# Retiming the bodies of a token tower: wider spread of the selection, earlier hand-over to the front, output addition in a stage of its own

## The chip, the cores and the metric

The kernel runs on one core of a Trainium2 chip. The metric is the device time of one execution in microseconds (us); lower is better. The median of three runs stands for the kernel, and one further execution was profiled.

## What is computed

The input is a batch of 8 sequences of 512 tokens. Each goes through a token embedding with a neighbour sum, one head of causal attention, and a product-key memory whose rows are themselves attended over causally. All arithmetic is float32 in the reference, and the dimension is 64.

```python
h = tok(x, mask, rel)                        # embed + (mask*rel) @ nbr, w1, layernorm, silu, w2
h = h + attn(layernorm(h))                   # 1 head, 512 x 512, causal
x = layernorm(h)
scores, idx = top16(q0 . keys0), top16(q1 . keys1)          # 8 heads, 64 keys a side
final, ind = top16(all 256 sums)             # softmax of the 16 scores
k = sum_k final * keys_table[ind];  v = sum_k final * values_table[ind]
sim = softmax(causal(q @ k.T));  out = (sim @ v) @ Wo       # 8 heads of 64
return h + out
```

## The kernel before

Work on each of the 8 sequences (batches) is cut into five strands, and every engine plays all of them in one order.

- **front** (b): token part, first attention and the scores `sim` of batch b. TensorE, VectorE and ScalarE take turns on it in 71 named stages (`FRONT`).
- **top** (b): the selection, on VectorE above all: for each of 4 tiles of 128 tokens the top 16 of 16 lanes, the candidates, the top 16 of those, then either one-hot matrices (`hots`, lines 1159 and 1161, heads 0 to 3) or indices and weights (lines 1167 to 1180, heads 4 to 7). A tile has 29 stages (`TOP`).
- **dense**: heads 0 to 3. The whole table of 4 heads passes through TensorE in 128 chunks of 128 rows for each batch. For a chunk, line 679 makes a log weight in a bank L, ScalarE takes its exponential (line 874), line 694 makes a second product in another L bank, VectorE masks with it (`dprob`, line 1191), and line 690 multiplies rows and weights into the bank `acc`. The tiles for it come through DRAM: SyncE writes `stage` to `split` (lines 377 and 381) and reads it back (line 393).
- **gather**: heads 4 to 7. An item is one tile and one head: GpSimd issues 16 indirect DMAs (line 484) into one of 3 `rows` slots, ScalarE scales them (`turned`, line 898), VectorE sums (`kvo`, line 1202), SyncE stores. A batch has 16 items, 128 in all. GpSimd may start item G only when ScalarE has scaled item G-3 (`pool.wait_ge(scaled, G - SLOTS + 1)`).
- **back** (b): the last attention of batch b in 4 pairs of heads, each pair in 4 slots, each slot in 4 stages: scores, maximum (line 1027), exponential (line 729), reciprocal (line 1031), then one slot later scaling, transposes and the product with the values (line 652). After a pair's last slot TensorE makes the product with `wo` into a bank X (line 638, the use `out`), and VectorE adds it to the output (line 1039).

Time is cut into bodies c = -2 to 8. Body c holds dense of batch c, top of batch c+1, front of batch c+2, back of batch c-1, the last 8 gather items of batch c in its first half and the first 8 of batch c+1 in its second. `body_order` gives every stage of a strand an even place in an interval of the body from 0 to 1, sorts them, and the sorted list `ORDER` is what every engine walks through. An engine executes in that order and waits by semaphore, so a strand's place in the list decides what it queues behind. No scheduler changes it. Dense has the interval 0 to 1, top 0 to `TOP_TO`, back 0 to `BACK_TO`, front `FRONT_AT` to 1, in bodies 1 to 5. Body 0 has no back and spreads front over all of it, body 6 has no front and spreads back over all of it, body 7 has neither top nor front, and body 8 holds the last part of back.

Seven banks of PSUM are given out from `ORDER` too. The strands other than dense share the ring X0, X1: each use of X takes the bank of the use two before it, and TensorE waits until that bank was read (`wait_room`).

Of the kernel before, what the change touches and what calls it, by code (L numbers as in the profile page):

```python
# [15 lines left out]
NT = T // P  # L16
# [20 lines left out]
HOTS = 2  # L37
OUTS = 2
LEAD = 8
FRONT_AT = 0.54  # L40
BACK_TO = 0.54
TOP_TO = 0.93
LAST_BACK_AT = 0.51
BEATS = 6

# [1 line left out]
       "cmax", "cat", "cdrop", "cnext", "clast", "worth", "hots0", "hots1", "hots2", "hots3", "eq0", "idx0", "eq1", "idx1", "wgt"]  # L47
STAIR_AT = {"hots1": 0, "hots2": 1, "hots3": 2, "eq0": 3}
SLOT_STAGES = 4


def attention_stages(slots):
    return SLOT_STAGES * (slots + 1) + 1


FRONT = (["mask0", "mask1", "rel0", "rel1", "rel2", "rel3", "emb", "nbr", "h", "mean0", "rstd0", "scale0", "gate", "gated", "silu", "tok",
          "mean1", "rstd1", "scale1", "ln1", "comp", "qA", "qB", "kA", "kB", "v"]
         + [f"a{j}" for j in range(attention_stages(NT))]
         + ["att", "mean2", "rstd2", "scale2", "ln2"] + [f"qpk{m}" for m in range(4)]
         + [f"sim{t}{s}" for t in range(NT) for s in range(2)])  # L60
# [8 lines left out]
def back_stages(b, part):  # L69
    return ["load", "soon", "q0", "k0"] + [f"a{j}" for j in range(attention_stages(NT * len(PARTS[b, part])))]  # L70


def attention_uses(key, j, slots, heads):

    n, r = divmod(j, SLOT_STAGES)
    if r == 0 and n < slots:
# [41 lines left out]
def even(key, k, lo, hi, rank):  # L118

    return [(lo + (hi - lo) * (j + 0.5) / k, rank, key) for j in range(k)]  # L120


def body_order(c):
# [6 lines left out]
    if 0 <= c + 2 < NB:  # L130
        line += even(("front", c + 2), len(FRONT), FRONT_AT if c > 0 else 0.0, 1.0, 3)
    if 0 <= c + 1 < NB:
        line += even(("top", c + 1), NT * len(TOP), 0.0, TOP_TO, 4)
    if 0 <= c - 1 < NB - 1:
        line += even(("back", c - 1, 0), len(back_stages(c - 1, 0)), 0.0, BACK_TO if c < NB - 2 else 1.0 if c < NB - 1 else LAST_BACK_AT, 2)
    if c == NB - 1:
# [77 lines left out]
def tower(nc, d, out):  # L214
    ctx = ExitStack()
    with ctx:
# [123 lines left out]
        def seq(b, part, n):  # L340
            return PAIR_AT[b, part, n][0]
# [14 lines left out]
        def _(sp):  # L356
# [51 lines left out]
            def back(b, part):  # L408
                load_pair(b, part, 0)
                for _ in range(4):  # L410
                    yield 0
                pairs = len(PARTS[b, part])
                for j in range(attention_stages(NT * pairs)):
                    n, r = divmod(j, SLOT_STAGES)
                    if r == 0 and n % NT == 1 and n // NT + 1 < pairs:
                        load_pair(b, part, n // NT + 1)
                    if j == attention_stages(NT * pairs) - 1 and (b, part + 1) not in PARTS:
                        sp.wait_ge(y_ready, b + 1)
                        sp.dma_start(out[b, :, :].rearrange("(t p) n -> p t n", p=P), y[:, :, :]).then_inc(y_out, 16)
                    yield 0  # L420
# [67 lines left out]
        def _(pe):  # L488
# [17 lines left out]
            def front(b):  # L506
# [50 lines left out]
                for j in range(attention_stages(NT)):  # L557
                    yield from s.to(f"a{j}")
                    n, r = divmod(j, SLOT_STAGES)
                    if r == 0 and n < NT:  # L560
# [41 lines left out]
            def back(b, part):  # L602
# [19 lines left out]
                for j in range(attention_stages(N)):  # L622
                    n, r = divmod(j, SLOT_STAGES)
                    if r == 0 and n < N:
# [87 lines left out]
        def _(act):  # L712
# [25 lines left out]
            def front(b):  # L738
# [23 lines left out]
                for j in range(attention_stages(NT)):  # L762
                    yield from s.to(f"a{j}")
                    n, r = divmod(j, SLOT_STAGES)
                    m = n - 1
# [144 lines left out]
        def _(dve):  # L910
# [20 lines left out]
            def grid(*use):  # L931
                return at.bank(*use)[:, 0:NT * D].rearrange("p (t n) -> p t n", n=D)
# [83 lines left out]
            def back(b, part):  # L1016
                key, pairs = ("back", b, part), len(PARTS[b, part])
                base = NT * seq(b, part, 0)
                for _ in range(4):
                    yield 0  # L1020
                N = NT * pairs
                for j in range(attention_stages(N)):
                    n, r = divmod(j, SLOT_STAGES)
                    if r == 1 and n < N:
                        at.wait_full(dve, *key, "S", n, 0)
                        at.wait_full(dve, *key, "S", n, 1)
                        V.tensor_reduce(negmax[:, n % 2, :], both[:, :, 0:(n % NT + 1) * P], AX.X, ALU.max, negate=True).then_inc(back_max, 1)  # L1027
                    if r == 3 and n < N:
                        at.wait_free(dve, *key, "S", n, 0)
                        at.wait_free(dve, *key, "S", n, 1)  # L1030
                        V.reciprocal(pinv[:, n % 2, :], psum[:, n % 2, :]).then_inc(back_inverse, 1)
                    m = n - 2
                    if r == 0 and m >= 0 and m % NT == NT - 1:
                        use = (*key, "out", m // NT)
                        so_far = tok[:, b % 3, :, :] if m < NT and part == 0 else y[:, :, :]
                        if m < NT and part == 0 and b:
                            dve.wait_ge(y_out, 16 * b)
                        at.wait_full(dve, *use)
                        V.tensor_tensor(y[:, :, :], grid(*use), so_far, ALU.add).then_inc(at.free(*use), 1)
                        at.wait_free(dve, *use)  # L1040
                        if m == N - 1 and (b, part + 1) not in PARTS:
                            dve.sem_inc(y_ready, 1)
                    yield 0
# [168 lines left out]
            n = mark(V.tensor_copy(spread[:, :, :].rearrange("p k n -> p (k n)"), w["spread"]))  # L1212
            wait(n)
            play(front=front, top=top, back=back, dense=dense, gather=gather)


# [61 lines left out]
```

## Time and profile before

| | us |
|---|---|
| median of 3 runs | 3121.96 (3114.97 to 3124.42) |
| the profiled execution | 3128.84 |
| its span, from first to last instruction | 3126.7 |
| busy VectorE / TensorE / GpSimd / ScalarE | 2572 / 2398 / 2092 / 1978 |

The profile shows one execution. "Busy" leaves out waiting and the time in which a DMA is being issued, so GpSimd's share understates how full its queue is. "Idle before, releaser" tells how long an engine stood before an instruction, and whose signal came last. Bodies can be found in the trace by VectorE's 1024 `dprob` instructions: the 128 of a batch are one body. They begin at 335.5, 676.3, 1050.0, 1410.6, 1772.4, 2134.2, 2496.1 and 2811.5 us from the span's start, and the last stands at 3084.2.

### The profile page before, as it was taken

How to read it: one execution, taken by the hardware profiler on the slowest of the kernel's cores; microseconds unless marked ns; L12 is line 12 of the kernel's file. 1: busy time of each engine (PE TensorE's matmuls, PEld its weight loads, DVE VectorE, ACT ScalarE, POOL GpSimd, SP SyncE). 2: the span in 40 equal slices, each digit the busy share in tenths (PEclk: the TensorE clock that was granted, in tenths of full speed). 3: DMA queues.
4: the chain of work that ended last, by engine and by line, in shares of the span. 5: the costliest groups of instructions: out<-in, count | busy, mean ns of one | idle time of the engine just before them, and what ended most of it. 6: DMA issues, size and time to landing. Idle time of an engine off the chain costs nothing.

```text
span 3126.7 us, 44368 instructions
## 1 busy us (share of the span) xinstructions
PE 2398.2 (77%) x10655; PEld 1214.6 (39%) x10848; DVE 2572.4 (82%) x9185; ACT 1978.2 (63%) x5169; POOL 2092.2 (67%) x2084
## 2 busy tenths in 40 slices
PE   4544477787878887788878888778877877788897
PEld 2323233344433444344433444334443433344444
DVE  2799599978889798989989889897989899985442
ACT  1234455667756776567765677567765676778764
POOL 1177777777777777677766777677776777777400
PEclk7655789999999999899999999899998999999998
DMA  2022434443443443344443443334433444444331
GB/s 67 30 62 62 119 98 120 119 122 114 117 123 111 132 124 99 110 113 135 116 121 102 122 119 109 112 108 132 126 103 86 120 125 121 123 125 134 107 95 35
DMA packets 440337, 337.48 MB, mean 108 GB/s; under 512 B 184401, under 2 KB 402193, under 8 KB 440081
## 3 DMA queue, kind: packets, MB, share of 16 engines
q1 hardware_dynamic: 372176, 197.46, 22.1%
q0 software_dynamic: 66560, 136.45, 15.7%
q8 instruction: 91, 1.49, 0.2%
q14 instruction: 166, 1.35, 0.1%
q10 hardware_dynamic: 1344, 0.72, 0.1%
HBM read 299.84 MB, written 34.60 MB: 107 GB/s over the span
## 4 chain that ended last, share of the span: by engine, by line
PE 28%; DVE 26%; POOL 22%; issue 14%; ACT 9%; DMA 1%; SPq 0%; DVEq 0%; ACTq 0%; POOLq 0%; another core or an unknown queue 0%
POOL rows L484 22%; PE acc L690 10%; DVE dprob L1191 5%; ACT turned L898 3%; PE L L679 3%; DVE kvo L1202 3%; DVE besti L1059 2%; PE L L694 2%; PE X L494 2%; DVE bestf L1171 2%; DVE hots L1159 2%; ACT dprob L874 2%; PE S L501 2%; PE X L652 2%; DVE sim L1064 1%
## 5 line engine op out<-in xcount | busy, mean ns | idle before, releaser
L484 POOL DMA_INDIRECT rows<-in_table,idx x2048 | 2061.4, 1007 | 813.3 <-issue 612.1
L690 PE MATMUL acc<-dprob,block_rows 128*128 128x512 f32 x2048 | 1116.2, 631 | 63.4 <-DVE dprob L1191 36.1
L1191 DVE SCALAR_TENSOR_TENSOR dprob<-L,dprob 128x512 f32<-128x512 f32 x1024 | 698.3, 683 | 276.9 <-PE L L694 134.0
L874 ACT ACTIVATE dprob<-L 128x512 f32<-128x512 f32 x1024 | 616.0, 602 | 357.2 <-PE L L679 290.2
L898 ACT ACTIVATE turned<-rows,wgt 128x128 f32<-128x128 f32 x2048 | 706.6, 497 | 57.5 <-DMA rows<-in_table,idx 39.9
L679 PE MATMUL L<-tile,spread 128*128 128x512 bf16 x896 | 359.1, 401 | 256.9 <-DVE dprob L1191 254.4
L690 PEld LDWEIGHTS acc<-dprob,block_rows 128*128 128x128 f32 x2048 | 409.0, 203 | 95.2 <-issue 46.2
L694 PE MATMUL L<-tile,spread 128*128 128x512 bf16 x959 | 384.2, 401 | 37.6 <-ACT dprob L874 27.7
L679 PEld LDWEIGHTS L<-tile,spread 128*128 128x128 bf16 x1024 | 103.6, 101 | 557.5 <-DVE dprob L1191 301.0
L1202 DVE TENSOR_REDUCE kvo<-turned 128x128 f32<-128x2048 f32 x128 | 291.6, 2278 | 28.2 <-ACT turned L898 28.0
L717 ACT ACTIVATE wide<-X 128x512 f32<-128x512 f32 (+3 forms) x352 | 165.1, 469 | 151.1 <-PE X L494 122.4
L668 PE MATMUL X<-ident,hots 128*128 128x128 bf16 x2048 | 164.9, 239 | 94.9 <-DVE hots L1161 82.0
L694 PEld LDWEIGHTS L<-tile,spread 128*128 128x128 bf16 x1024 | 103.9, 102 | 316.0 <-issue 240.9
L668 PEld LDWEIGHTS X<-ident,hots 128*128 128x128 bf16 x2048 | 151.2, 151 | 159.8 <-DVE hots L1161 131.9
L1059 DVE FIND_INDEX8 besti<-best,sim 128x8 uint32<-128x64 f32 x1024 | 201.7, 218 | 0.0
L729 ACT ACTIVATE prob<-S,negmax 128x128 f32<-128x128 f32 (+3 forms) x288 | 148.3, 523 | 35.2 <-DVE negmax L1027 27.6
L1161 DVE TENSOR_TENSOR hots<-hots,worth 128x2048 bf16<-128x2048 bf16 x128 | 156.8, 1225 | 4.4
L652 PE MATMUL X<-wide,kvp 128*64 128x128 f32 x1280 | 109.0, 303 | 62.0 <-issue 36.0
L1159 DVE TENSOR_TENSOR hots<-key_at,best 128x2048 bf16<-128x2048 bf16 x128 | 155.6, 1216 | 0.1
L736 ACT ACTIVATE prob<-prob,pinv 128x128 f32<-128x128 f32 (+3 forms) x288 | 146.4, 555 | 8.9 <-DVE pinv L1004 4.6
L494 PE MATMUL X<-ident,prob 128*128 128x128 f32 x720 | 131.3, 284 | 15.4 <-ACT prob L736 14.0
L501 PE MATMUL S<-kP,qP 64*128 64x128 f32 (+3 forms) x576 | 138.7, 505 | 2.4 <-ACT prob L729 1.1
(143 smaller groups left out, 2940.5 us busy)
## 6 DMA issues: line engine op xcount, KB each, us to landing
block_rows<-in_dense SPq DMA_DIRECT2D x256, 256.0 KB
tile<-split SPq DMA_DIRECT2D x1024, 64.0 KB
rows<-in_table,idx POOLq DMA_INDIRECT x2048
kvp<-kept SPq DMA_DIRECT2D x32, 512.0 KB
split<-stage SPq DMA_DIRECT2D x32, 384.0 KB
rel<-in_rel SPq DMA_DIRECT2D x8, 1024.0 KB, 6.3
kept<-kvo SPq DMA_DIRECT2D x128, 64.0 KB
kept<-dkv SPq DMA_DIRECT2D x64, 128.0 KB
```

The lines of the kernel that those rows point to most:

```text
L484: pool.indirect_dma_start(rows[:, G % SLOTS, s, :], None, d["table"], bass.IndirectOffsetOnAxis(idx[b % 2][:, t, k:k + 1], 0)).then_inc(ro ...
L501: mm(at.bank(*key, "S", n, a)[:, 0:m], q[a * D:(a + 1) * D, i * P:m], k[a * D:(a + 1) * D, 0:m], start=True, stop=False)
L668: last = mm(at.bank(*key, "stair", hd)[:, 0:P], hots[hd % HOTS][:, :, a], ident16[:, :], start=(a == 0), stop=(a == TOPK - 1))
L679: mm(at.bank("L", n)[:, :], spread[:, n % 2, :], tile[:, u % TILES, :], start=True, stop=True).then_inc(at.full("L", n), 1)
L690: mm(acc[:, :], block_rows[:, k % RING, j, :], dprob[v % 3][:, :], start=(v % NCHUNK == 0), stop=(v % NCHUNK == NCHUNK - 1)).then_inc(bloc ...
L694: mm(at.bank("D", n)[:, :], spread[:, 2 + n % 2, :], tile[:, n // 2 % TILES, :], start=True, stop=True).then_inc(at.full("D", n), 1)
L874: fn(dprob[n % 3][:, :], at.bank("L", n)[:, :], ACT.Exp).then_inc(at.free("L", n), 1)
L898: last = fn(turned[:, G % TURNED, :, s], rows[:, G % SLOTS, s, :], ACT.Copy, scale=wgt[b % 2][:, t, h * TOPK + s:h * TOPK + s + 1])
L1059: m[r] = mark(V.max_index(inds(r)[:, lo:lo + 8], vals(r)[:, lo:lo + 8], src(r)))
L1159: done(V.tensor_tensor(hots4, key_at[:, :, :].unsqueeze(1).to_broadcast([P, 2, NK, TOPK]), best16[:, :, hd, :].unsqueeze(2).to_broadcast([ ...
L1191: V.scalar_tensor_tensor(mine[:, :], at.bank("D", v)[:, :], float(TOPK) + 0.5, mine[:, :], ALU.is_gt, ALU.mult).then_inc(at.free("D", v), 1)
L1202: V.tensor_reduce(kvo[:, G % OUTS, :], turned[:, G % TURNED, :, :], AX.X, ALU.add).then_inc(summed, 1)
```

## The change

Four constants, and one stage. The selection is spread over 0 to 0.97 of a body instead of 0 to 0.93. Back ends at 0.52 instead of 0.54, and front begins there. VectorE's addition of a pair's output moves from stage 0 of the slot (where TensorE makes the product that it reads) to stage 1, behind that slot's maximum. The number of attention stages grows by one, so that the last addition has a place: back has 74 stages instead of 73, and front 72 instead of 71. The intervals of body 7 (`LAST_BACK_AT`) stay.

```diff
-FRONT_AT = 0.54
-BACK_TO = 0.54
-TOP_TO = 0.93
+FRONT_AT = 0.52
+BACK_TO = 0.52
+TOP_TO = 0.97
 LAST_BACK_AT = 0.51
...
+OUT_AT = 1
...
 def attention_stages(slots):
-    return SLOT_STAGES * (slots + 1) + 1
+    return SLOT_STAGES * (slots + 1) + 1 + OUT_AT
...
-                    if r == 0 and m >= 0 and m % NT == NT - 1:
+                    if r == OUT_AT and m >= 0 and m % NT == NT - 1:
                         use = (*key, "out", m // NT)
```

What that does to the instruction order, by the two places which are spoken of below. The first is VectorE at the end of body 4, where it selects for batch 5; `hot`, `bestf`, `idx` and `wgt` belong to the selection, `kvo` to gather, and the last `dprob` rows of the body are followed by `best<-sim` of the next one. Before:

```order
L1170 TENSOR_TENSOR hot<-hot,candi 128x1728
L1171 TENSOR_REDUCE bestf<-hot 128x32
L1173 TENSOR_TENSOR idx<-bestf,head_base 128x32
L1202 TENSOR_REDUCE kvo<-turned 128x128
L1191 SCALAR_TENSOR_TENSOR dprob<-L,dprob 128x512
L1177 TENSOR_REDUCE fsum<-fin 128x8
L1178 RECIPROCAL fsum<-fsum 128x8
L1179 COPY inv<-fsum 128x4
L1180 TENSOR_TENSOR wgt<-fin,fsum 128x64
L1191 SCALAR_TENSOR_TENSOR dprob<-L,dprob 128x512 x7
L1202 TENSOR_REDUCE kvo<-turned 128x128
L1191 SCALAR_TENSOR_TENSOR dprob<-L,dprob 128x512 x3
```

Now (one line is added above, so line numbers are one higher):

```order
L1192 SCALAR_TENSOR_TENSOR dprob<-L,dprob 128x512
L1168 TENSOR_TENSOR hot<-finx,iota 128x1728
L1192 SCALAR_TENSOR_TENSOR dprob<-L,dprob 128x512 x2
L1171 TENSOR_TENSOR hot<-hot,candi 128x1728
L1172 TENSOR_REDUCE bestf<-hot 128x32
L1174 TENSOR_TENSOR idx<-bestf,head_base 128x32
L1192 SCALAR_TENSOR_TENSOR dprob<-L,dprob 128x512
L1178 TENSOR_REDUCE fsum<-fin 128x8
L1179 RECIPROCAL fsum<-fsum 128x8
L1180 COPY inv<-fsum 128x4
L1181 TENSOR_TENSOR wgt<-fin,fsum 128x64
L1192 SCALAR_TENSOR_TENSOR dprob<-L,dprob 128x512 x2
```

Before, ten `dprob` follow the selection's last instruction with only one `kvo` among them; now five do (the next rows are one `kvo` and three more `dprob`). One more group of `hot`, `bestf` and `idx` stands right ahead of the rows shown as now.

The second place is the last output addition of back in body 4 (`gate<-X`), on VectorE. Before:

```order
L1191 SCALAR_TENSOR_TENSOR dprob<-L,dprob 128x512
L1069 MAX best<-sim 128x8 x8
L1191 SCALAR_TENSOR_TENSOR dprob<-L,dprob 128x512
L1039 TENSOR_TENSOR gate<-X,gate 128x256
L1059 MAX_INDEX besti<-best,sim 128x8 x8
```

Now:

```order
L1192 SCALAR_TENSOR_TENSOR dprob<-L,dprob 128x512
L1060 MAX_INDEX besti<-best,sim 128x8 x8
L1192 SCALAR_TENSOR_TENSOR dprob<-L,dprob 128x512
L1060 MAX_INDEX besti<-best,sim 128x8 x8
L1040 TENSOR_TENSOR gate<-X,gate 128x256
```

The addition now has one group of the selection more between itself and the `dprob` that stood right ahead of it. On TensorE at the third output of the same body the uses of X that follow the product with `wo` stand like this now:

```order
L639 MATMUL X<-wo,oT 128x64 x4
L680 MATMUL L<-tile,spread 128x512
L691 MATMUL acc<-dprob,block_rows 128x512
L695 MATMUL L<-tile,spread 128x512
L495 MATMUL X<-ident,prob 128x128
L680 MATMUL L<-tile,spread 128x512
L691 MATMUL acc<-dprob,block_rows 128x512
L695 MATMUL L<-tile,spread 128x512
L495 MATMUL X<-ident,prob 128x128
```

The second `X<-ident,prob` takes the bank that the addition frees. In `ORDER` the addition stood 4 to 13 places ahead of the use that takes its bank back, over the 12 outputs of back in batches 3, 5 and 6; now it stands 1 to 11 ahead.

## Rows read from the trace of the kernel before

**Rows 1.** Waits by who waited for whom (us, times, longest), whole span, GpSimd.

```profile
POOL rows L484 <- ACT turned L898: 93.7, 43, 6.7
```

**Rows 2.** Line 484: its instructions (ns min/median/max, first and last start).

```profile
L484 POOL DMA_INDIRECT rows<-in_table,idx x2048: 939/947/3086, 145.7 to 2941.9; - x187
```

**Rows 3.** Bodies 0, 4, 6, 7: us, then busy PE, PEld, DVE, ACT, POOL; granted clock.

```profile
335.50:676.30 340.80, 254.60 (x943) 117.10 (x960) 303.42 (x1108) 196.62 (x489) 261.35 (x260) 0.90 0.42 116
...
1772.40:2134.20 361.80, 294.22 (x1331) 148.92 (x1357) 320.02 (x1147) 245.88 (x647) 263.25 (x261) 0.93 0.41 116
...
2496.10:2811.50 315.40, 250.93 (x1171) 122.32 (x1193) 296.92 (x1089) 227.03 (x598) 241.91 (x242) 0.97 0.43 123
2811.50:3084.20 272.70, 250.33 (x1188) 124.96 (x1209) 132.55 (x198) 201.36 (x540) 99.34 (x106) 0.99 0.37 105
```

**Rows 4.** Waits of GpSimd in body 4 (1772.4 to 2134.2).

```profile
POOL rows L484 <- ACT turned L898: 22.2, 10, 6.6
```

**Rows 5.** Waits in body 0: GpSimd for its own issue, ScalarE for gathered rows.

```profile
POOL rows L484 <- issue: 78.0, 256, 0.3
...
ACT turned L898 <- DMA rows<-in_table,idx: 20.6, 4, 11.1
```

**Rows 6.** Waits of GpSimd in body 7, and all that it waits for there.

```profile
POOL rows L484 <- issue: 32.3, 106, 0.3
```

**Rows 7.** Line 484 alone: stretches of 16 items each (us, GpSimd busy).

```profile
704.00:1046.20 342.20, 256.46 (x256) 0.94 0.41 115
1768.20:2130.00 361.80, 259.47 (x256) 0.93 0.41 116
```

**Rows 8.** Body 4 in three stretches, all engines.

```profile
1772.40:1948.60 176.20, 146.47 (x748) 75.04 (x763) 162.80 (x624) 135.83 (x374) 133.25 (x133) 0.96 0.42 120
1948.60:2111.70 163.10, 125.30 (x509) 61.44 (x517) 146.78 (x505) 93.86 (x236) 112.99 (x110) 0.90 0.38 109
2111.70:2134.20 22.50, 22.45 (x77) 12.44 (x78) 10.44 (x22) 16.19 (x38) 17.00 (x19) 1.00 0.46 132
```

**Rows 9.** VectorE in order of time, end of body 4 (start, us, idle before).

```profile
2101.73 1.04 DVE L1167 TENSOR_TENSOR hot<-finx,iota 128x1728 uint16<-128x1728 bf16 x1
...
2105.32 1.05 DVE L1170 TENSOR_TENSOR hot<-hot,candi 128x1728 uint16<-128x1728 uint16 x1
2106.40 1.95 DVE L1171 TENSOR_REDUCE bestf<-hot 128x32 f32<-128x1728 uint16 x1
2108.39 0.19 DVE L1173 TENSOR_TENSOR idx<-bestf,head_base 128x32 uint32<-128x32 f32 x1
...
2118.30 0.69 DVE L1191 SCALAR_TENSOR_TENSOR dprob<-L,dprob 128x512 f32<-128x512 f32 x1 [1.76 <-PE L L694]
2121.62 0.69 DVE L1191 SCALAR_TENSOR_TENSOR dprob<-L,dprob 128x512 f32<-128x512 f32 x1 [2.63 <-ACT dprob L874]
```

**Rows 10.** Waits of VectorE in body 4, line 1039.

```profile
DVE gate L1039 <- PE X L638: 5.2, 3, 2.5
```

**Rows 11.** Waits of TensorE for VectorE in body 4, the two longest.

```profile
PE L L679 <- DVE dprob L1191: 29.2, 19, 4.5
...
PE X L494 <- DVE rel L954: 5.4, 1, 5.4
```

**Rows 12.** VectorE's groups by line in body 4: busy us, mean ns.

```profile
L1027 DVE TENSOR_REDUCE negmax<-S 128x2 f32<-128x256 f32 (+3 forms) x16 | 13.0, 812 | 0.0
```

**Rows 13.** SyncE's queue in order of time, end of body 4.

```profile
2095.54 0.37 SPq L381 DMA_DIRECT2D split<-stage  x1
...
2111.22 1.09 SPq L393 DMA_DIRECT2D tile<-split  x2
```

**Rows 14.** The page, DMA issues: KB each, median us to landing.

```profile
rel<-in_rel SPq DMA_DIRECT2D x8, 1024.0 KB, 6.3
```

**Rows 15.** All engines in order of time, a gather beside a pair of `hots`.

```profile
1905.89 1.22 DVE L1159 TENSOR_TENSOR hots<-key_at,best 128x2048 bf16<-128x2048 bf16 x1
...
1906.49 1.44 POOL L484 DMA_INDIRECT rows<-in_table,idx  x1 [0.30 <-issue]
```

## The prediction

> **What bounds the kernel now.** I read the end first. In body 7 VectorE is busy 132.55 of 272.70 us and GpSimd issues its gathers without one wait for another engine [rows 3, 6]. The last gather starts at 2941.9 [rows 2]; the rest of the span, 3126.7 - 2942.9 = 184 us, is the last attention, which needs the last item and which the change leaves where it is. So the end is GpSimd's last gather plus 184 us. GpSimd's first gather starts at 145.7 [rows 2], and between the two the only time in which it is not issuing is its wait for ScalarE to free a slot: 93.7 us in 43 waits [rows 1]. Every gather has 0.30 us ahead of it anyway (78.0 us over 256 [rows 5]), so 93.7 - 43 x 0.30 = 81 us of this is real standing. **The span can shrink only by what that 81 us loses**, as long as the last stretches stay bound by GpSimd.
>
> Then where the standing arises. In body 0 there is none: ScalarE waits 20.6 us for gathered rows instead [rows 5], and 340.80 us is GpSimd's own pace. Two stretches of 16 items give that pace: 342.20 us where it hardly stands, and 361.80 us, less 22.2 - 10 x 0.30 = 19.2 us of standing, which is 342.6 us [rows 4, 7]. Bodies 2 to 5 last 360.6 to 361.9 us, and body 4 shows them all. There the other engines are 19.2 us a body slower than GpSimd, and it must wait for them. Five bodies (1 to 5) give 5 x 19.2 = 96 us, of which 81 turn into standing. The first 15 us are taken up by the three slots. I use this as the rule of the sum: **standing = 5 x (P - 342.6) - 15, not below 0**, with P the period of a body that the other engines need.
>
> What sets P: VectorE. In body 4 it is busy 320.02 of 361.80 us, against 294 for TensorE and 246 for ScalarE [rows 3]. In the three stretches of that body it is 92, 90 and 46 per cent busy: 162.80 of 176.20, 146.78 of 163.10, and 10.44 of 22.50 us [rows 8]. The last is the hole behind the end of the selection, where chunks go at the pace of TensorE and ScalarE, and VectorE stands 1.76 and 2.63 us ahead of single `dprob` [rows 9].
>
> **Selection over 97 per cent.** No work is added. By the order of both kernels, among the last ten `dprob` of the body there now stand the second compare (1.04 us), two groups of `hot`, `bestf` and `idx` (1.05 + 1.95 + 0.19 = 3.2 us each) and the four short sums, which were there already. The first compare stands right at the edge. That is 1.04 + 2 x 3.2 = 7.4 us that moves in, 8.5 us with the first compare. The hole has 22.50 - 10.44 = 12.1 us of idle VectorE [rows 8], so it fits; I charge 1 us for places where it meets the 16.19 us of ScalarE. The 339.3 us ahead of it lose 8 us of VectorE work. VectorE is busy 91 per cent there, so the saving is at most 8 and at least what is left if TensorE (272 of 339 us busy) takes over half of the time, 4 us. I take 7, the value near the upper end, because VectorE's rows show almost no waits longer than 1 us there. Less 1 us in the hole, 6 us.
>
> **Output addition a stage later.** VectorE stands 5.2 us in 3 waits in body 4 for the product with `wo` [rows 10]. A stage later it does other work meanwhile: at the last output one group of `MAX_INDEX`, at the others the slot's maximum. The wait goes; what is late next is `dprob`, whose producer TensorE was delayed by the same chain. Bounds: 5.2 gained, or 0 if TensorE was the late one all along. I take 3. The other side of it is the X ring. The addition frees its bank later, and now stands as little as 1 place ahead of the use that needs it, where it was 4. No row shows this wait. The nearest ones are TensorE's waits for VectorE's `dprob`, 29.2 us in 19, or 1.5 us each, at the longest 4.5 [rows 11]. Four outputs a body give 0 to 4 x 1.5 = 6 us on TensorE, which has 67.6 us free in a body [rows 3]. I take 0 on the path.
>
> **Hand-over at 52 per cent.** Back is pressed from 54 to 52 per cent, with a stage more: its stages come 2.54 instead of 2.68 us apart. Of its VectorE work (16 maxima, 13.0 us [rows 12]) half a microsecond moves. TensorE's and ScalarE's shares of the first half go up by 4 per cent of back's, some 5 and 3 us, and they have 30 and 40 us free there [rows 8]. Front gets 48 instead of 46 per cent, and the wait of TensorE for `rel` at its start (5.4 us [rows 11]) is moved, not removed. Gain and cost lie between -3 and +3 us; I take a gain of 1.5 us, because the second half, where GpSimd does its standing, is the one that is relieved.
>
> **Queues that are passed.** SyncE writes the last stair and then reads the first tiles of the next batch. The order leaves 15.7 us between the two now [rows 13], and about 6 us after the change. SyncE will wait for the write to land there. Both transfers are smaller than one that lands in 6.3 us [rows 14]. Write and read, 12.6 us at most, fit in the 22 us up to the first chunk of the next body, so this costs 0; it would show as TensorE waiting for `tile` at a body's start. In body -1 nothing changes for GpSimd: the same 118 rows of VectorE stand ahead of the first index, so 145.7 stays. Body 0 is at GpSimd's pace already, and gains nothing. Bodies 6 and 7 had no standing.
>
> **Sum.** P falls by 6 + 3 + 1.5 = 10.5 us, from 361.8 to 351.3. Standing is then 5 x 8.7 - 15 = 28.5 us, and 81 - 28.5 = 52.5 us go. I take 50. Of the span, 3126.7 - 50 = 3076.7. The profiled execution took 3128.84, the median is 3121.96; from the median, 3121.96 - 50 = **3072 us**.
>
> A further weight is on GpSimd's pace. A gather beside a pair of `hots` takes 1.44 us where the median is 0.947 [rows 2, 15], and over 16 items busy time is 259.47 us where 256 x 0.947 would be 242.4 [rows 2, 7]. That is 17 us a body. The Trainium skill, "SBUF — State Buffer", section "Who interferes with whom", states that VectorE and GpSimd share one port pair and that the loser is blocked for the whole instruction. By that lock, a gather that used to be standing still would now meet such an instruction: 19.2 of 361.8 us of standing, so 5 per cent of 17 us, 0.9 us a body. The sum would be 3077 by the rule, 3072 without it. I stay with 3072, since the 342.20 us stretch with hardly any standing was not slower than the other.
>
> **Rivals.** *GpSimd becomes the only bound.* If the 8.5 us, the 5.2 us and 3 us from the hand-over are all saved and the second half no longer stands, P is 345.1, the standing 5 x 2.5 - 15 is below 0, and all 81 us go: 3041. For it: VectorE is the bound in nine tenths of a body. Against it: each engine stands a little at each exchange, and of those 41.8 us of idle VectorE only 17 are in places that the change touches. *Little comes through.* The hole takes the work, but TensorE sets the rest: 4 - 1 us from the selection, 1 from the addition, 0 from the hand-over, P = 357.8, standing 61, gain 20: 3102. For it speaks that TensorE shows 146.47 of 176.20 us in the first stretch [rows 8], and that back gets denser just there. *The X ring turns it round.* TensorE stands at the bank of all four outputs for the longest wait in rows 11, 4.5 us, 18 us a body, in the stretch where it is 83 per cent busy, and dense stands with it. P = 361.8 - 10.5 + 18 = 369.3, standing 118.5, which is 37.5 us more than now: 3160. It decides from 10.5 / 4 = 2.6 us a wait on. Against it: VectorE runs at most about a chunk (2.8 us) behind TensorE, and the use comes 1 to 6 places of some 0.8 us after the addition. *It does nothing.* The saved time is taken back in the next wait for `dprob`: P within 2 us of now, 3112 to 3131.
>
> **Chances.** Forecast (3055 to 3090) 0.50, GpSimd alone (3036 to 3055) 0.14, little (3090 to 3112) 0.19, nothing 0.09, X ring 0.08. The range runs from 3040 to 3110; it leaves out 0.17 above and some 0.03 below. A measurement of this kernel can tell about 0.3 per cent, 9.4 us, from no change. Faster by more than that (under 3112.6): 0.83. Within: 0.09. Slower: 0.08.
>
> **What would show it.** GpSimd's waits for ScalarE: 93.7 us should fall to 30 to 45. Body 4's span between `dprob` 512 and 640: 351, with the last 22 us over 80 per cent busy on VectorE. Line 1040's wait in a body: under 1 us instead of 5.2. GpSimd's last gather: near 2892, and the rest still 184 us. The prediction is wrong if bodies 2 to 5 stay at 360 (the saving was never on the path), if TensorE waits on line 1040, or if the 184 us at the end change, since then GpSimd no longer sets it.

## The result, and the profile after

The changed kernel takes 3030.54 us (median of 4 runs, 3029.22 to 3035.78) against 3122.51 us, the median of 4 runs of the kernel before (the three ahead of the prediction and one more). The ratio is 0.9713, with a 95% interval of 0.9693 to 0.9733: 92 us less. The forecast was 3072 us with a range of 3040 to 3110, so the sign was right and the size fell outside the range. The profiled execution has a span of 3027.4 us, 99.3 us less than before. (The compared medians give 92 us: the profiled execution of before was slower than its median, and the one of after a little faster than its own.)

GpSimd first: its waits over the whole span (us, times, longest), and its gather instruction (ns min/median/max, first and last start). They answer to [rows 1, 2].

```profile
POOL rows L485 <- issue: 623.4, 2046, 0.3
POOL rows L485 <- DVE idx L1174: 107.4, 1, 107.4
```

```profile
L485 POOL DMA_INDIRECT rows<-in_table,idx x2048: 940/945/2590, 144.8 to 2840.8; - x187
```

The wait for ScalarE, 93.7 us before, has left the list. From its first gather at 144.8 us to its last GpSimd never stands longer than the 0.3 us of its own issue. The last gather starts at 2840.8 instead of 2941.9, and what follows is still 3027.4 - 2841.7 = 186 us (184 before). So the end is still GpSimd's last gather plus a nearly fixed rest, and all 81 us of standing are gone. The other 18 us lie in the gathers themselves, in the profile page's group of the line, first after, then before (busy us, mean ns | idle before):

```profile
L485 POOL DMA_INDIRECT rows<-in_table,idx x2048 | 2043.3, 998 | 731.1 <-issue 623.4 <-DVE idx L1174 107.4 <-PE X L598 0.3
```

```profile
L484 POOL DMA_INDIRECT rows<-in_table,idx x2048 | 2061.4, 1007 | 813.3 <-issue 612.1 <-DVE idx L1173 107.6 <-ACT turned L898 93.7
```

The bodies 0, 1, 4, 6 and 7 of after (us, then busy PE, PEld, DVE, ACT, POOL, granted clock), to be laid beside [rows 3]:

```profile
335.40:673.60 338.20, 252.39 (x943) 117.02 (x960) 303.12 (x1108) 196.39 (x489) 258.97 (x261) 0.92 0.43 117
673.60:1025.90 352.30, 286.18 (x1332) 144.75 (x1356) 319.88 (x1148) 247.07 (x648) 269.72 (x272) 0.96 0.45 121
1705.50:2046.80 341.30, 283.38 (x1332) 143.22 (x1356) 319.07 (x1147) 246.05 (x647) 261.48 (x263) 0.97 0.45 123
2388.10:2699.30 311.20, 248.93 (x1172) 122.14 (x1193) 296.56 (x1088) 225.15 (x596) 238.39 (x240) 0.97 0.46 124
2699.30:2983.00 283.70, 253.88 (x1190) 127.17 (x1211) 133.49 (x198) 202.43 (x541) 107.68 (x115) 0.97 0.37 103
```

Body 4 went from 361.80 to 341.30 us. VectorE's work is the same (320.02, 319.07), so its idle time halved, 41.8 to 22.2 us. Body 0, which was forecast to gain nothing, is 2.6 us shorter, and GpSimd is busy 2.4 us less in it. Body 7 is 11 us longer: it begins earlier now, and waits for the gathers, which GpSimd issues at its own pace.

Body 4 in three stretches, chunks 0 to 63, 64 to 119 and 120 to 127, of after, and then the second and third of before (the first is that of [rows 8]; the third begins one or two chunks later than there):

```profile
1705.50:1874.20 168.70, 143.56 (x779) 75.48 (x792) 158.90 (x589) 137.22 (x378) 128.79 (x132) 0.99 0.46 124
1874.20:2030.20 156.00, 123.27 (x494) 57.38 (x503) 147.68 (x535) 96.83 (x242) 120.05 (x119) 0.95 0.44 120
2030.20:2046.80 16.60, 16.55 (x63) 10.36 (x62) 12.49 (x25) 12.00 (x29) 12.64 (x14) 1.00 0.49 144
```

```profile
1948.60:2115.90 167.30, 129.50 (x520) 62.88 (x529) 148.52 (x510) 96.38 (x242) 116.28 (x113) 0.90 0.39 109
2115.90:2134.20 18.30, 18.25 (x66) 11.00 (x68) 8.70 (x17) 13.66 (x34) 13.72 (x16) 1.00 0.46 135
```

The last eight chunks take in the selection's end and are 1.7 us shorter all the same; the last ten, which are the hole of [rows 8], are as long as before (22.1 and 21.9 us). The first stretch lost 7.5 us (176.20 to 168.70), the second 11.3.

### The profile page after: what moved, and what is told of

Its sections match the earlier page's. It is cut to its first block, busy times and chain, and to the rows that moved or that the text cites. A ratio compares the mean times of both kernels' runs of the same rounds, so it can differ in the third digit from the quotient of the medians.

```text
span 3027.4 us, 44387 instructions
## 1 busy us (share of the span) xinstructions
PE 2347.1 (78%) x10661; PEld 1189.0 (39%) x10848; DVE 2568.4 (85%) x9185; ACT 1979.6 (65%) x5169; POOL 2074.0 (69%) x2084
## 4 chain that ended last, share of the span: by engine, by line
POOL 50%; issue 19%; PE 16%; DVE 12%; ACT 3%; DMA 1%; SPq 0%; DVEq 0%; POOLq 0%; ACTq 0%; another core or an unknown queue 0%
POOL rows L485 49%; PE acc L691 6%; DVE dprob L1192 2%; PE L L680 1%; PE X L495 1%; PE S L502 1%; PE L L695 1%; DVE kvo L1203 1%; PE X L653 1%; DVE hots L1160 1%; DVE besti L1060 1%; ACT turned L899 1%; DVE bestf L1172 1%; POOL emb L471 1%; ACT dprob L875 1%
## 5 line engine op out<-in xcount | busy, mean ns | idle before, releaser
L691 PE MATMUL acc<-dprob,block_rows 128*128 128x512 f32 x2048 | 1091.6, 618 | 31.7 <-issue 13.6
L680 PE MATMUL L<-tile,spread 128*128 128x512 bf16 x896 | 353.8, 395 | 251.6 <-DVE dprob L1192 246.7
L691 PEld LDWEIGHTS acc<-dprob,block_rows 128*128 128x128 f32 x2048 | 401.0, 199 | 85.7 <-issue 38.0
L695 PE MATMUL L<-tile,spread 128*128 128x512 bf16 x965 | 378.4, 392 | 41.4 <-ACT dprob L875 31.8
L1203 DVE TENSOR_REDUCE kvo<-turned 128x128 f32<-128x2048 f32 x128 | 291.5, 2277 | 22.4 <-ACT turned L899 22.2
L653 PE MATMUL X<-wide,kvp 128*64 128x128 f32 x1280 | 101.4, 288 | 67.9 <-issue 57.6
```

The lines of the kernel that those rows point to most:

```text
L680: mm(at.bank("L", n)[:, :], spread[:, n % 2, :], tile[:, u % TILES, :], start=True, stop=True).then_inc(at.full("L", n), 1)
L691: mm(acc[:, :], block_rows[:, k % RING, j, :], dprob[v % 3][:, :], start=(v % NCHUNK == 0), stop=(v % NCHUNK == NCHUNK - 1)).then_inc(bloc ...
L695: mm(at.bank("D", n)[:, :], spread[:, 2 + n % 2, :], tile[:, n // 2 % TILES, :], start=True, stop=True).then_inc(at.full("D", n), 1)
L1203: V.tensor_reduce(kvo[:, G % OUTS, :], turned[:, G % TURNED, :, :], AX.X, ALU.add).then_inc(summed, 1)
```

## The experiments

Each of them is timed against the kernel before on the same chip. "P" is the mean length of bodies 2 to 5 by the first `dprob` of each in the run's trace; it is 361.5 for the kernel before and 340.6 for the changed one. The profiled execution of the kernel before was 6 us above its median, so a difference of P to it is too large by up to some 1 us (an estimate: 6 us over its bodies). The runs come from several chips, so two of them are best compared by their ratios to the kernel before.

### Each edit alone

Selection at 0.97 alone:

```diff
-TOP_TO = 0.93
+TOP_TO = 0.97
```

> The kernel before with the selection over 0.97 alone. Theory A (each edit takes its own part off the pace of the other engines, P, and GpSimd's standing falls by 5 us for each us of P): P falls by 7 to 8 us from 361.8, to about 354, GpSimd stands about 42 us instead of 81, so about 3083 us. Theory B (the selection alone is what counts): P falls to 345 or less, nearly no standing, 3035 to 3050 us. Theory C (only the three together do it): under 9 us gained, above 3112 us.

3061.3 us, ratio 0.9798 (0.9781 to 0.9814), P = 349.2. This is 12.3 us off P, where theory A had 7 to 8 and my prediction 6. In body 4 the three stretches are 169.60, 165.20 and 16.60 us:

```profile
1731.30:1900.90 169.60, 144.66 (x750) 75.28 (x762) 159.03 (x590) 135.33 (x374) 130.28 (x130) 0.97 0.45 123
```

VectorE's busy time in the first stretch fell by 162.80 - 159.03 = 3.8 us and the stretch by 6.6. Spreading work thinner took idle time away too. Something new came with it: GpSimd now also waits for the selection's indices, beside the one long wait ahead of its first gather, which is the 107.8.

```profile
POOL rows L484 <- DVE idx L1173: 113.5, 3, 107.8
POOL rows L484 <- ACT turned L898: 24.1, 9, 4.8
```

Output addition in a stage of its own, alone:

```diff
+OUT_AT = 1
-    return SLOT_STAGES * (slots + 1) + 1
+    return SLOT_STAGES * (slots + 1) + 1 + OUT_AT
-                    if r == 0 and m >= 0 and m % NT == NT - 1:
+                    if r == OUT_AT and m >= 0 and m % NT == NT - 1:
```

> The kernel before with the output addition in a stage of its own, alone. Theory A: the 5.2 us of waiting on line 1039 go from P, P = 357, standing 57 us, about 3098 us. Theory B: under 9 us gained. Theory C: as B. My prediction had 3 us of P, 3107 us.

3116.97 us, ratio 0.9983 (0.9971 to 0.9994), P = 358.5: 3.0 us of P, the forecast value, but 7 us of time where 5 x 3.0 = 15 were forecast with it. The wait of 5.2 us in body 4 is down to 0.4, and TensorE now stands once a body for the bank that the addition frees. Whether this is what is missing of the 5.2 was not tested.

```profile
DVE gate L1040 <- PE X L639: 0.4, 1, 0.4
PE X L495 <- DVE gate L1040: 1.9, 1, 1.9
```

Hand-over at 0.52 alone:

```diff
-FRONT_AT = 0.54
-BACK_TO = 0.54
+FRONT_AT = 0.52
+BACK_TO = 0.52
```

> The kernel before with the hand-over at 0.52 alone. Theory A: TensorE's wait for rel at the start of front (5.4 us before, 1.1 us after) belongs to this edit and goes, P = 357 to 359, 3098 to 3108 us. Theory B and C: within 9 us of before. The prediction had 1.5 us of P, 3114 us.

3090.1 us, ratio 0.9880 (0.9862 to 0.9898), P = 354.1: 7.4 us of P. The second stretch went from 167.30 to 156.60 us, the first grew by 0.8:

```profile
1753.30:1930.30 177.00, 143.80 (x772) 74.72 (x786) 162.84 (x626) 137.94 (x378) 131.14 (x134) 0.99 0.44 119
1930.30:2086.90 156.60, 122.24 (x496) 57.62 (x504) 147.14 (x505) 94.43 (x235) 114.99 (x113) 0.95 0.42 117
```

Alone, the three take 12.3 + 3.0 + 7.4 = 22.7 us off P; together 20.9, and there GpSimd itself holds the bodies up.

### Each edit left out

The changed kernel with `TOP_TO = 0.93`:

> The changed kernel with the selection back at 0.93: hand-over and output stage remain. Theory A: P = 361.8 less 5 less 4 = 353, standing 37, 3078 us. Theory B: 3100 us or more. Theory C: 3112 us or more.

3059.8 us, ratio 0.9788 (0.9771 to 0.9804), P = 346.9. GpSimd hardly stands (9.4 us of waits for ScalarE), but its gathers are 24 us longer than in the changed kernel. So most of the 30 us between the profiled spans (3057.4 and 3027.4) lies in them; why they are longer was not found.

```profile
L485 POOL DMA_INDIRECT rows<-in_table,idx x2048 | 2067.7, 1010 | 736.6 <-issue 619.5 <-DVE idx L1174 107.8 <-ACT turned L899 9.4
```

The changed kernel with both hand-over constants at 0.54:

> The changed kernel with the hand-over back at 0.54: selection at 0.97 and output stage remain. Theory A (parts add): P about 346, standing near 0 to 5 us, 3040 to 3050 us. Theory C (only together): above 3090 us. Theory D (what is left is GpSimd's own pace, so the last edit adds nothing): within 9 us of 3031 us.

3077.43 us, ratio 0.9866 (0.9845 to 0.9887), P = 350.8.

The changed kernel with `OUT_AT = 0` (which takes the additional stage away too):

> The changed kernel with the output addition back in stage 0 and one attention stage fewer. Theory A: P about 349, standing 15 to 20 us, 3050 to 3060 us, with some 5 us of waiting on the addition in a body. Theory C: above 3090 us. Theory D: within 9 us of 3031 us.

3058.07 us, ratio 0.9802 (0.9782 to 0.9821), P = 348.1. In body 4 VectorE waits 3.9 us for the product with `wo`.

None of the theories describes all of it. The output addition is worth 7 us alone, 27.5 us when the other two are there (3058.07 to 3030.54), and it costs some 12 to 21 us when only the wide selection is there (3059.9 to 3072.4 between the profiled spans, 0.9798 to 0.9866 between the ratios). It shifts the last attention against the selection by small steps; that it matters where the two meet is an argument that no run tests. Part of what it costs with the wide selection alone can be seen: GpSimd's waits for indices, apart from the first, went from 5.7 us (113.5 - 107.8, in top_only) to 14.0 us in no_hand, four waits at chunk 91 of bodies 2 to 5, and its waits for ScalarE by 5.8 us. Why the output addition makes the indices late was not found.

```profile
POOL rows L485 <- DVE idx L1174: 121.6, 5, 107.6
POOL rows L485 <- ACT turned L899: 29.9, 10, 5.2
```

### Who sets the pace

15 gathers an item instead of 16, in both kernels; the last selected row is left out and the fifteenth stands in for it:

```diff
-                for s in range(TOPK):
+                for s in range(TOPK - 1):
                     k = h * TOPK + s
...
-(G // SLOTS + 1) * 16 * TOPK)
+(G // SLOTS + 1) * 16 * (TOPK - 1))
...
-rows[:, G % SLOTS, s, :], ACT.Copy,
+rows[:, G % SLOTS, min(s, TOPK - 2), :], ACT.Copy,
```

> The kernel before with 15 instead of 16 gathers an item: the last selected row of heads 4 to 7 is not fetched, and ScalarE scales the fifteenth again in its place. GpSimd's pace falls from 342.6 by 16 x 1.3 = 21 us to about 322 us a body. If the other engines set the period of bodies 2 to 5, it stays at 361.8 us and GpSimd stands 40 us in each. Bodies 0 and 1 become shorter, and the end, 8 half-items at 20 us, too: 3122 - 30 to - 50, 3070 to 3090 us. If GpSimd were what sets the period of those bodies, 341 us a body.

3088.46 us, ratio 0.9898 (0.9872 to 0.9924). A body near the middle still takes 361.80 us (the four bodies 2 to 5 take 360.1 on average): the other engines set the kernel before, as the prediction said.

```profile
1395.80:1757.60 361.80, 298.07 (x1358) 149.04 (x1356) 320.00 (x1149) 245.88 (x646) 248.00 (x244) 0.93 0.40 113
```

> The changed kernel with 15 instead of 16 gathers an item: the last selected row of heads 4 to 7 is not fetched. It lays open the pace of the other engines. If GpSimd alone sets the changed kernel, P is below 341 us and the time falls by nearly 128 x 1.3 = 166 us minus what the others then hold back. If the others had come down to 341 us of their own, bodies 2 to 5 stay at 340 to 341 us, GpSimd stands some 20 us in each again, and the gain comes from bodies 0, 1, 6 and 7 only: 30 to 60 us, 2970 to 3000 us. Theory A of the prediction, with P = 351, would show 351 us in bodies 2 to 5.

2983.18 us, ratio 0.9560 (0.9532 to 0.9588). The bodies do not get shorter, and GpSimd waits for ScalarE again:

```profile
1341.60:1683.00 341.40, 287.31 (x1357) 144.23 (x1357) 319.04 (x1147) 246.01 (x647) 242.43 (x245) 0.97 0.43 120
1683.00:2024.70 341.70, 287.46 (x1357) 144.57 (x1357) 319.15 (x1148) 246.02 (x648) 242.23 (x245) 0.97 0.43 120
```

```profile
POOL rows L485 <- ACT turned L899: 112.2, 44, 6.6
```

So the other engines' own pace in the changed kernel is 341.5 us a body, and not 351. That is almost what GpSimd needs: 338.90 us for 16 items, in two stretches of the changed kernel (line 485 alone).

```profile
700.70:1039.60 338.90, 255.91 (x256) 0.96 0.45 121
1717.50:2056.40 338.90, 255.89 (x257) 0.97 0.45 123
```

### What the hand-over edit does

Front at 0.52 with back still to 0.54:

> The kernel before with front starting at 0.52 and back still ending at 0.54. Clump theory (what the hand-over edit gives is that the mask of rel, 2.5 us, no longer falls between the same two dprob as a kvo, 2.3 us, and a group of MAX_INDEX): the two stretches of 7 and 6 us between dprob at chunks 67 and 68 of a body go, P falls by 5 to 7 us as with hand_only (354.2), about 3090 to 3100 us. Density theory (it is the room that front and back get): about half of hand_only's 34 us, 3105 us.

3076.94 us, ratio 0.9863 (0.9846 to 0.9881), P = 351.7.

Back to 0.52 with front still from 0.54:

> The kernel before with back ending at 0.52 and front still starting at 0.54. The mask of rel, the kvo and the MAX_INDEX stay between the same two dprob. Clump theory: within 9 us of before, chunk 68 still over 7 us. Density theory: about half of hand_only's gain, 3105 us.

3118.82 us, ratio 0.9998 (0.9989 to 1.0008), P = 359.2.

Both at 0.50:

> The kernel before with both back's end and front's start at 0.50. If the gain of hand_only came from the room, going on the same way gives more in the second half and costs in the first: 3070 to 3100 us, second stretch (chunks 64 to 120) below hand_only's 157.9 us. Clump theory: no trend; the time follows the stretches between dprob that are longer than 4 us, whatever the share: their excess over 4 us, 20.4 us a body in hand_only and 29.5 before, tells P.

3061.89 us, ratio 0.9817 (0.9801 to 0.9834), P = 348.2. The whole gain of the edit is in front's earlier start; pressing back gives nothing alone. Whether pressing back also takes some of front's gain is not clear: the ratios of front_52 and hand_only, 0.9863 and 0.9880, have intervals that overlap. And it goes on: with both at 0.50 the time is 15 us below front_52 on the same chip.

Last, only the mask of `rel` moved. In the kernel before, VectorE plays it for batches 3 to 7 in stages 65 and 66 of back instead of front's first two:

```diff
+MASK_AT = 65
...
-                yield from s.to("mask0")
-                dve.wait_ge(rel_in, b * 16 + 16)
...
+                    if b + 3 < NB and part == 0 and j == MASK_AT:
+                        own = mask_own(b + 3)
+                    if b + 3 < NB and part == 0 and j == MASK_AT + 1:
+                        mask_all(b + 3, own)
```

> The kernel before, with one thing moved in batches 3 to 7: VectorE's mask of rel (8 instructions, 3.4 us) is played in stages 65 and 66 of back, 3 per cent of a body earlier, between other dprob than the kvo and the MAX_INDEX; hand-over, selection and output addition stay where they are. Clump theory: the stretches of 6.0 and 7.6 us at chunks 67 and 68 and TensorE's wait of 5.4 us for rel go, the excess over 4 us falls from 29.5 to some 24 us a body, P to 355 to 357, standing to 45 to 55, 3085 to 3097 us. Room theory (front_52 gains since front has more of the body): 3110 us or more, within 9 us of before.

3112.23 us, ratio 0.9957 (0.9934 to 0.9980), P = 358.4. This lies between the two theories: 13 us gained, a third of front_52's 42. The excess over 4 us fell nearly as the clump theory said, to 25.3 us, but P and the time fell by less. TensorE's wait for `rel` has left its list, and the second stretch is 163.60 us (from 167.30), where front_52 has 158.10:

```profile
1941.50:2105.10 163.60, 130.64 (x529) 62.74 (x527) 147.88 (x505) 96.12 (x241) 115.87 (x113) 0.90 0.40 112
```

```profile
1916.30:2074.40 158.10, 129.47 (x529) 61.77 (x528) 147.87 (x506) 95.69 (x239) 113.46 (x113) 0.91 0.41 115
```

A clump is here a run of other VectorE work between two `dprob`, long enough to make TensorE and ScalarE wait. What it does can be read in the kernel before, at the hand-over in body 4: TensorE in order of time (start, us, idle before), and two stretches there.

```profile
1962.15 0.38 PE L679 MATMUL L<-tile,spread 128*128 128x512 bf16 x1 [2.31 <-DVE dprob L1191]
1962.37 1.02 PE L690 MATMUL acc<-dprob,block_rows 128*128 128x512 f32 x2
1963.23 0.38 PE L694 MATMUL L<-tile,spread 128*128 128x512 bf16 x1
1969.02 1.11 PE L494 MATMUL X<-ident,rel 128*128 128x128 f32 x4 [5.42 <-DVE rel L954]
1969.93 0.63 PE L679 MATMUL L<-tile,spread 128*128 128x512 bf16 x1
1970.35 1.91 PE L690 MATMUL acc<-dprob,block_rows 128*128 128x512 f32 x2
...
1975.00 0.60 PE L494 MATMUL X<-ident,rel 128*128 128x128 f32 x4
```

```profile
1967.30:1974.10 6.80, 4.86 (x13) 3.36 (x15) 5.49 (x19) 1.60 (x4) 5.58 (x5) 0.50 0.17 53
1974.10:1991.20 17.10, 14.34 (x54) 7.28 (x54) 13.41 (x64) 12.00 (x31) 8.39 (x9) 1.00 0.60 182
```

VectorE is busy without a gap there with `kvo`, `MAX_INDEX` and the mask between two `dprob`. TensorE stands 2.31 us for a bank of L and 5.42 us for the masked `rel`, and for 6.80 us from 1967.3 on, still within the second wait, its granted clock is 0.50, the lower level of 1.2 GHz: four transposes take 1.11 us instead of 0.60, and the pair of products into `acc` 1.91 instead of 1.02. Then VectorE in its turn waits 1.3 and 1.1 us for the next `dprob`. In this place the clump costs twice, by the waits and by the slower clock behind them. The Trainium skill, "TensorE: Matmul & The Clock Gate", section "Part 1: The HAM clock gate", has the half rate as the idle state and 2.4 GHz as the busy one; the trace agrees, with these rows.

Two sums over bodies tell the kernels apart. The first is the excess of the time between successive `dprob` over 4 us (bodies 2 to 5, us a body), the second P:

```
kernel      excess   P        kernel      excess   P
before       29.5   361.5     hand_50      18.8   348.2
back_52      26.8   359.2     no_top       15.3   346.9
out_only     25.5   358.5     no_out       12.7   348.1
mask_early   25.3   358.4     after        11.3   340.6
top_only     21.9   349.2
no_hand      20.9   350.8
front_52     20.7   351.7
hand_only    20.3   354.1
```

Over the twelve P follows the excess by about 1 us per us, with single kernels up to 4 us off that line (top_only below, no_out above). Only mask_early changes this one clump and nothing else: 4.2 us of excess and 3.1 us of P. For the others it is a relation and no proof: part of a long stretch is waiting, which P holds as well.

### GpSimd's own pace, and an earlier first gather

The changed kernel without the multiplication of the one-hot matrices by their weights:

```diff
-                    V.tensor_tensor(hots4, hots4, worth[:, hd, :, :].unsqueeze(2).to_broadcast([P, 2, NK, TOPK]), ALU.mult).then_inc(hot_ready, 1)
```

> The changed kernel without the multiplication of the one-hot matrices by their weights (line 1162 of the changed kernel, 128 instructions of 1.2 us): the selected keys' weights of heads 0 to 3 are left out. VectorE has 19.6 us a body less to do. The changed kernel never has GpSimd standing, so a gain can only come from shorter gathers. If these instructions hold GpSimd up for the time that they overlap its long gathers (80 us of overlap, of a lengthening of 106 us in all), it gains 25 to 45 us: 2985 to 3005 us. If they do not hold it up, within 9 us of 3031 us.

3021.2 us, ratio 0.9661 (0.9638 to 0.9685): 9 us less than the changed kernel by the medians and by the profiled spans (3018.8 against 3027.4), 16 by the ratios; far from the 25 to 45, and at the edge of "do not hold it up". VectorE has 157 us less to do, and GpSimd's gathers are just 3.6 us shorter in all. The first gather starts 3.5 us earlier, and the rest behind the last is 1.6 us shorter, which makes up the difference of the spans.

```profile
L485 POOL DMA_INDIRECT rows<-in_table,idx x2048 | 2039.7, 996 | 727.6 <-issue 623.5 <-DVE idx L1173 104.1
```

That this instruction overlaps long gathers did not make it their cause.

Last, the changed kernel with front of batch 1 spread from 0.22 of body -1 instead of 0:

```diff
+FIRST_FRONT_AT = 0.22
...
-FRONT_AT if c > 0 else 0.0, 1.0, 3)
+FRONT_AT if c > 0 else FIRST_FRONT_AT if c == -1 else 0.0, 1.0, 3)
```

> The changed kernel with front of batch 1 (body -1) played from 0.22 instead of 0 of its body, so that fewer of its instructions stand ahead of the first index. If the changed kernel is bound by GpSimd from its first gather (144.8 us) to its last, every us by which the first gather comes earlier goes off the end: first gather at 135 to 138 us, 3021 to 3025 us. If other engines bind somewhere in between, the first gather comes earlier and the time stays at 3030 us.

3021.79 us, ratio 0.9690 (0.9674 to 0.9706), against 0.9713 (0.9693 to 0.9733) for the changed kernel. The intervals overlap; the medians, from two chips, are 8.75 us apart, the profiled spans 6.7 (3020.7 against 3027.4). The first gather starts 9.2 us earlier, the last 5.5:

```profile
L486 POOL DMA_INDIRECT rows<-in_table,idx x2048: 940/944/2588, 135.6 to 2835.3; - x187
```

So most of what the first gather gains arrives at the end, as it should where GpSimd's queue sets the time nearly from end to end. That no wait stands between its gathers in the changed kernel says the same. As a faster kernel this one is probable, not shown.

## Why the prediction was wrong, point by point

- **The bound and the rule of the sum: right up to the cap; the cap was wrong.** The rest behind the last gather stayed at 184 to 187 us in all kernels that fetch all rows. For the ten kernels between the two, 3126.7 - 81 + (5 x (P - 342.6) - 15), each with its own P, gives the profiled span within 5 us. With P = 341.5 the rule gives less than 0, so no standing, and none was left. But the prediction added that "the span can shrink only by what that 81 us loses", and the changed kernel is 18 us below that. The rule tells the end, not the standing: hand_only stands 71.9 - 27 x 0.30 = 64 us where it gives 43, since its gathers are 17 us shorter in sum and the other engines set the pace. There shorter gathers turn into standing; in the changed kernel, where none is left, they turn into time. The 15 us, put down to the three slots, were a remainder and are not read from any row: the kernel before stood only 3.2 us, in 3 waits, in body 1.
- **"Selection over 97 per cent", 6 us of P: the step that failed first.** top_only has 12.3 (10.4 in body 4). I let the time ahead of the hole shrink by at most the 8 us of VectorE work that leaves it. Cut ahead of the last ten `dprob`, as there, body 4 of the kernel before and of top_only read:

```profile
1772.40:2112.10 339.70, 272.17 (x1256) 136.68 (x1281) 309.94 (x1129) 229.78 (x610) 246.64 (x243) 0.93 0.40 115
2112.10:2134.20 22.10, 22.05 (x76) 12.24 (x77) 10.07 (x21) 16.10 (x38) 16.60 (x19) 1.00 0.45 131
```

```profile
1731.30:2060.70 329.40, 269.54 (x1258) 136.15 (x1281) 301.66 (x1117) 229.87 (x610) 247.50 (x245) 0.94 0.43 118
2060.70:2082.70 22.00, 21.95 (x76) 12.14 (x76) 17.76 (x32) 15.88 (x39) 16.82 (x18) 1.00 0.47 137
```

  8.3 us of VectorE work left, as counted, but the time shrank by 10.3 us: 2.0 us of idle VectorE went with it. And the 1 us charged in the hole did not come; it is as long as before. I had taken a bound on work for a bound on time, and held VectorE's idle time fixed. The reading behind it, "almost no waits longer than 1 us there", was wrong: VectorE has nine such waits ahead of the hole, 16.9 of its 30 us of idle time. In the changed kernel there are five, 5.7 us in all. That idle time is where the three edits together gained: 19.6 of the 20.5 us of body 4.
- **"Hand-over at 52 per cent", 1.5 us of P: the step that was furthest off.** hand_only has 7.4 and front_52 9.8. I wrote that TensorE's wait of 5.4 us for `rel` "is moved, not removed". After the change it is 1.1 us:

```profile
PE X L669 <- DVE gate L1040: 1.8, 1, 1.8
PE X L495 <- DVE rel L955: 1.1, 1, 1.1
```

  It had been long because a `kvo` and a `MAX_INDEX` group stood beside the mask, and at 0.52 they do not. Moving the mask alone gives 3.1 us of the 9.8 (mask_early). The rest comes with the room or with other stages' neighbours; hand_50 speaks for room, and what the shares are stays open.
- **"Output addition", 3 us of P: the size was met alone** (out_only, 3.0), between bounds of 0 and 5.2 that no row narrowed, so in part by luck. Within the whole change it is worth more, 7.5 us of P (no_out). TensorE's wait for the addition's bank, charged with 0 and named as a sign of being wrong, exists: the first row above, 1.8 us once a body (1.9 in out_only). It is far from the 4 x 4.5 us of the rival, and what it costs was not tested.
- **Queues that are passed, 0: right.** SyncE now reads the next batch's first tiles 6.0 us behind the last stair's write, 15.7 us before [rows 13]:

```profile
2025.08 0.37 SPq L382 DMA_DIRECT2D split<-stage  x1
...
2031.11 1.08 SPq L394 DMA_DIRECT2D tile<-split  x2
```

  TensorE waited for a tile once in the whole run, 8.9 us at its start. The first gather is at 144.8 (145.7 before).
- **GpSimd's pace, taken as constant at 342.6: missed by 3.7 us a body.** The pace of 16 items is 338.90 us. Part of this is a reading: in the stretch of 342.20 us "where it hardly stands" GpSimd stood 3.2 - 3 x 0.30 = 2.3 us, so its pace there was 339.9. The rest is in the gathers, 259.47 us busy in the second stretch before and 255.89 after. This is the term behind the 18 us, and the forecast put it at nothing. I weighed a rule of the Trainium skill ("SBUF — State Buffer", section "Who interferes with whom") by which it should have got slower by 0.9 us a body. It did not, and half of the `hots` instructions could be taken away for 3.6 us. The section has the full block for VectorE's modes that use both ports; of a `tensor_tensor` with both inputs in SBUF, as here, it says that it contends only with GpSimd's reads, and it infers that descriptor generation, which needs the write side, is not held up by it. The 3.6 us agree with that. The 3077 us that the prediction gave for the rule were a slip besides: as long as the other engines need 351.3 us a body, by its own sum, gathers 0.9 us slower cost standing and no time. What lengthens one gather in ten (up to 2590 ns against 945) was not found.
- **The rivals.** "GpSimd becomes the only bound" is what happened, with 0.14 of my chances, and its 3041 us are 10 too many: it counts only the 81 us, and not the 18 of shorter gathers, of which the medians show some 11. The X ring and "little comes through" did not occur. P of the other engines is 341.5 where the forecast had 351.3: 20 us of gain a body instead of 10.5. That alone makes 81 instead of 52.5 us, inside the range. The measured time lies below it because the range ended at 3040, with 81 us as the most there was to gain, and that was a cap on standing only.

The sum as it came out: 81 us of standing, 18 us of shorter gathers, 1 us at the start, less 2 us at the end: 98 of the 99.3 us between the profiled spans.

## What to carry to other kernels

Where several strands are played in one fixed order on engines that wait for each other, look at how the work of the fullest engine falls between the instructions that others wait for, and not only at its busy share: here the same 320 us of VectorE work gave periods from 341 to 362 us. A cap worked out from one engine's standing holds the durations of its instructions fixed; put them into the range as well. When the runs of single edits don't add up, a setting found fast beside one edit has to be measured again beside the next.

## What was not expected of the hardware

The granted clock rose where the order became more even. In body 4 it is 0.93 before [rows 3] and 0.97 after, and TensorE's busy time fell from 294 to 283 us for the same work. The clock alone does not tell the period: hand_only has 0.97 too with P = 354.1, and front_52 0.94 with 351.7.

```profile
1753.30:2105.30 352.00, 284.39 (x1332) 143.41 (x1357) 318.73 (x1147) 246.31 (x648) 259.96 (x261) 0.97 0.44 119
```

```profile
1741.30:2092.80 351.50, 295.79 (x1358) 147.85 (x1356) 319.36 (x1148) 245.57 (x648) 261.75 (x260) 0.94 0.43 119
```

GpSimd's gathers sum up to between 2039 and 2068 us over kernels that issue the same 2048 of them, and only the order of the other engines differs between them (in after_nomul their work too).
